# Routing steps of a query tile over 12 heads instead of 16, and an earlier mark of the largest logits

## The edit

The heads behind the last head of a tile at which its routing steps stand are changed, and in GpSimd's loop the mark for the tile before stands ahead of the first power of the current tile.

```diff
-    STATS, POWER, SCALE, RESIDUAL, STATS3, POWER3 = 2, 3, 4, 5, 6, 7
-    TURN, ROUTE, NEGATE, HIGHEST, RANK, FIND = 10, 11, 12, 13, 15, 16
+    STATS, POWER, SCALE, RESIDUAL, STATS3, POWER3 = 1, 1, 2, 2, 3, 3
+    TURN, ROUTE, NEGATE, HIGHEST, RANK, FIND = 6, 7, 8, 9, 11, 12
     END = LAST + FIND + 1
...
                 if r < TILES:
                     add_beta(r)
+                if r >= 1:
+                    mark_largest(r - 1)
+                if r < TILES:
                     power(0, r)
                 if r >= 1:
-                    mark_largest(r - 1)
                     choose_expert(r - 1)
```

## What the kernel has to compute

```python
h = jnp.concatenate([tokens(x), txt], axis=1)          # 4 x 577 rows of 128
h = h + attn(_layernorm(h))
h = h + ffn(_layernorm(h))

# attn: the scores of a head, softmax, values, projection, a second normalisation
scores = jnp.einsum('bqhk,bshk->hbqs', q, k) / np.sqrt(K)
scores = jnp.where(scores == 0, -1e9, scores)
y = projected(softmax(scores)) + bo + x
attn = (y - mu) * rsqrt(var + 1e-06) * gamma + beta

# ffn: the expert with the highest logit, times its probability
probs = softmax(xt @ Ws + bs)
out = prob_max * (gelu(xt @ W1[e] + b1[e]) @ W2[e] + b2[e])     # e = argmax(probs)
```

## Where the time went without the edit

| what | us |
|---|---|
| three runs, median | 600.33 |
| the profiled execution: time, span | 600.37, 598.8 |
| TensorE busy in 290 to 420 us (130 us of the loop) | 129.16 |
| VectorE busy in the same 130 us | 109.10 |
| last sum of a head starts (loop ends) | 508.08 |
| last mark of largest logits starts | 518.97 |
| first load of sorted rows starts | 526.76 |
| VectorE, one of each: sums of a row | 0.28 |
| ... mean and variance | 0.17 |
| ... scale, residual | 0.34 each |
| ... highest order of the marked | 0.16 |

### Profiler output for the unedited kernel

One profiled execution on the slowest core, in us unless ns is written; L12 is line 12 of the kernel. 1 busy time (PEld: TensorE's weight loads), 2 busy tenths in 40 slices (PEclk: granted clock), 3 DMA queues, 4 the chain that ended last, 5 costly groups with the idle time before them and its releaser, 6 DMA issues. The chain is left out here.

```text
span 598.8 us, 12876 instructions
## 1 busy us (share of the span) xinstructions
PE 541.2 (90%) x4058; PEld 500.7 (84%) x4058; DVE 417.3 (70%) x1182; ACT 362.2 (60%) x852; POOL 171.7 (29%) x398
## 2 busy tenths in 40 slices
PE   4897699999999999999999999999999999159983
PEld 3895469999989999999998998999999998149883
DVE  2413577988978978978798887878888886224432
ACT  3103457766766776777677677676677665226651
POOL 3101000023133133133133223223423333724433
PEclk9557899999999999999999999999999999659997
DMA  9809499610110110110110110011011100064550
GB/s 264 192 0 302 111 272 276 151 37 2 41 41 6 37 41 3 37 40 7 37 41 14 29 39 18 24 41 41 1 43 37 42 5 3 9 202 158 184 197 11
DMA packets 41678, 45.47 MB, mean 76 GB/s; under 512 B 3365, under 2 KB 32527, under 8 KB 41484
## 3 DMA queue, kind: packets, MB, share of 16 engines
q1 hardware_dynamic: 37420, 40.32, 25.3%
q0 software_dynamic: 1792, 3.15, 1.8%
q10 hardware_dynamic: 2400, 1.18, 0.8%
HBM read 12.90 MB, written 13.60 MB: 44 GB/s over the span
## 5 line engine op out<-in xcount | busy, mean ns | idle before, releaser
L1114 PE MATMUL O<-V,stage 128*128 128x128 f32 (+1 forms) x1600 | 205.6, 275 | 0.8 <-DVE y_row L821 0.8
L1114 PEld LDWEIGHTS O<-V,stage 128*128 128x128 f32 (+1 forms) x1600 | 191.1, 192 | 1.9 <-issue 1.6
L452 ACT ACTIVATE stage<-PT 128x640 f32<-128x640 f32 x160 | 112.1, 700 | 22.8 <-PE PT L1100 22.0
L444 ACT ACTIVATE prob<-stage,rmax 128x577 f32<-128x577 f32 x160 | 123.6, 772 | 3.1 <-DVE rmax L803 2.2
L796 DVE TENSOR_SCALAR stage<-SL 128x577 f32<-128x577 f32 x160 | 119.7, 748 | 4.7 <-PE SL L1089 4.3
L803 DVE CUSTOM_DVE_ANT_0 stage<-SL,stage 128x577 f32<-128x577 f32 x160 | 120.6, 754 | 1.1
L1089 PE MATMUL SL<-KHL,QS 128*128 128x290 f32 x320 | 116.8, 379 | 4.3 <-issue 4.2
L1100 PE MATMUL PT<-ident,prob 128*128 128x128 f32 (+1 forms) x800 | 115.3, 275 | 0.9 <-ACT stage L452 0.2
L821 DVE SCALAR_TENSOR_TENSOR y_row<-O,rden,y_row 128x128 f32<-128x128 f32 x160 | 56.1, 351 | 62.5 <-PE O L1114 57.4
L1100 PEld LDWEIGHTS PT<-ident,prob 128*128 128x128 f32 (+1 forms) x800 | 93.1, 142 | 3.3 <-issue 3.3
L1089 PE MATMUL SL<-KHL,QX 128*128 128x290 f32 x320 | 90.9, 298 | 0.0
(11 more groups left out here) (163 smaller groups left out, 679.1 us busy)
## 6 DMA issues: line engine op xcount, KB each, us to landing
QX<-QS SPq DMA_DIRECT2D x40, 256.0 KB, 3.7
rows_by_expert<-blank SPq DMA_DIRECT2D x8, 1254.0 KB, 13.7
V<-stage SPq DMA_DIRECT2D x25, 322.0 KB, 2.7
stage<-in_x_dram SPq DMA_DIRECT2D x12, 196.0 KB
stage<-in_L_ffn_W_dram SPq DMA_DIRECT2D x1, 2048.0 KB, 8.4
stage<-in_L_tok_W_dram SPq DMA_DIRECT2D x1, 1176.0 KB, 5.4
V<-rows_by_expert SPq DMA_DIRECT2D x17, 66.0 KB, 2.0
h_row<-in_txt_dram ACTq DMA_DIRECT2D x4, 256.0 KB, 12.7
```

The lines of the kernel that those rows point to most:

```text
L444: nc.scalar.activation(prob[:, g % 2, :], score[:, g % 2, :], ACT.Exp, bias=rmax[:, g % 2:g % 2 + 1], scale=-1.0, accum_out=den[:, g % 4:g ...
L452: nc.scalar.activation(pT[:, g % 2, :], PTf[:, 0:NT * P], ACT.Copy).then_inc(pt_evac, 1)
L1114: last = nc.tensor.matmul(O[:, 0:D], pT[0:n, g % 2, t * P:(t + 1) * P], Vt[b % 2][0:n, t, h * D:(h + 1) * D], start=(t == 0), stop=(t == NX))
```

## On the chip

New time over old: 1.0193, so slower.

The changed kernel takes 611.54 us (median of four runs, 610.27 to 612.84) against 600.09 us: a ratio of 1.0193, 95% interval 1.0159 to 1.0226. The profiled execution has 610.32 us and a span of 608.7 us, so 9.9 us more than the span before.

The account below looks back on a forecast made before the run. TensorE, busy 129.16 of 130 us, was taken to bound the loop, with VectorE's maximum barely in time, and a serial chain the end behind it. Tail -2.4 plus loop about 7 net gave 605 us, range 597.5 to 612.

Parts of the forecast that it names:

- The tail: Serial chain behind the loop: power starts earlier (1.6 us), tile 18's work leaves the way (some 0.8 us); about 2.4 us less.
- The place of the loss: Loop, step behind the next queries' low parts: VectorE's maximum comes some 1.2 us later, so TensorE's following work waits.
- The margin ahead of that wait: Step behind the low parts: maximum ends near 307.6, TensorE's values near 307.7, leaving 0.1 to 0.2 us.
- about 7 net: Whole loop: 18 tiles losing 0.4 to 0.9 us each (7 to 16 us), less returned waits; about 7 us more.
- relief of old waits: Loop: scores' existing waits for VectorE's maximum, 3.6 us in all, could be returned at most.
- One smaller gain: Step before the low parts, which the place search leaves: up to 0.3 us of the maximum's delay won back.
- VectorE's lead absorbs the crowding: Loop: VectorE's later, emptied steps absorb the added work, only the tail counts, 598 us; chance of faster 0.30.

## Afterwards

### Why the direction was right and the size too small

**Main cause.** The routing work of a tile on VectorE was put two to a step into the three steps in which VectorE has little or no room, ahead of the maximum on which the next scores and exponentials wait. (One step is one head; in the first of the three VectorE also splits off the low parts of the next tile's queries, 1.41 us.) The loop took 14.0 us more (421.4 to 435.4 us from the first to the last sum of a head), and the tail, which the change shortens, returned 2.3 us. By steps, the one in which the low parts of the next queries are made lost 9.3 us, the two behind it 3.7 and 4.1 us, and the two after these gave back 3.2 us. With all three pairs one step later, the low parts' step, which then kept the highest order alone, lost nothing (that kernel lost elsewhere and took 620.8 us in all). With sums and mean left in it and the other two pairs one step later, it lost 9.3 us again, and the step behind it, then without routing work, was 4.4 us shorter than before instead of 3.7 us longer (621.6 us in all). When only the idle handovers in the two steps behind the low parts were filled, the loop got 5.4 us back and the kernel took 606.4 us.

**The tail: forecast 2.4 us less, measured 2.33.** The prediction said that the scatter of tile 17 leaves the path and the last power starts as soon as the mean is there (1.6 us; from mean to scale it went from 2.73 to 1.14 us). It said that the rest, 0.8 us, comes from tile 18's work leaving the way: the third sums follow the residual 0.29 us sooner, and the second power follows the third mean 0.50 us sooner. It also said that the scatter of tile 18 would still stand ahead of the last mark; it ends at 530.80 and the mark starts at 530.86.

**The place of the loss: right.** The prediction had the maximum behind the low parts some 1.2 us later. In the tile that was read, from the sum of a head that opens the low parts' step to the next step's maximum it is 5.72 us (331.32 to 337.04), and 4.68 us in the kernel before (324.38 to 329.06): 1.04 us. The scores then wait 0.58 us. The margin ahead of that wait was read as 0.1 to 0.2 us; in this tile of the kernel before VectorE is idle for 0.26 us there. Of the 0.64 us that sums, mean and highest order take in the low parts' step, 0.12 us fill the handover between the zero marks and the maximum, and the other 0.52 us lengthen the step in full (3.55 to 4.07 us), as VectorE itself is the limit there. 18 such tiles make 9.4 us, and the step lost 9.3 in all.

**The step that failed: "about 7 net" in the loop; it was 14.0.** From it came the forecast of 605 us where the kernel took 611.5. The two terms that it was worked out from held, and the 7 was too small for them; a third was put at nothing.
- It priced 18 tiles at 0.4 to 0.9 us, 7 to 16 us, for the low parts' step and the one behind it. These two lost 13.0 us (9.3 and 3.7), 0.72 us a tile.
- It took off at most 3.6 us for relief of old waits, those of the scores for the maximum. The two relieved steps gave back 3.2 us. The two terms are thus 9.8 us net: about 7 was taken from the lower part of the 4 to 16 us that the two allow, without a reason given.
- It gave no price to the third pair, third sums and third mean, in the step with the first key chunk, which lost 4.1 us. With this pair moved one step on, that next step took 4.3 us more than in the changed kernel, though the place search had left it. With it the sum is 13.9 us.

One smaller gain did not come: up to 0.3 us a tile was to be won back where the place search leaves the step ahead of the low parts. VectorE's waits for the place fell from 2.5 to 0.7 us, but that step, into which the change puts the negation of the logits, got less than 0.1 us shorter over all tiles.

**The handovers are part of it.** The prediction named a handover only between sums and mean. Scale followed by residual holds VectorE 0.45 us, scale followed by the zero marks 0.26; sums followed by mean 0.33, followed by the zero marks 0.20. Filling two of the three returned 5.4 of the 14.0 us. With the three pairs alone, at their old distances and in steps without low parts, the kernel took 607.6 us against 601.0. The Trainium skill, Perfetto Trace Analysis, section DVE / Act Engine Instruction, says that VectorE signals its semaphore only once the memory has acknowledged all bytes, while a following instruction may begin its reads when the former has left the arithmetic units. By that rule, an independent successor overlaps the end of its predecessor and a dependent one doesn't; the 0.26 against 0.45 us agree.

**The other side, "VectorE's lead absorbs the crowding", did not come.** The relieved steps come after the crowded ones; they returned 3.2 of 17.1 us. GpSimd's new order, the mark ahead of the power, is not to blame: with the old order put back alone the kernel took 635.7 us in one run, as VectorE then waited 21.8 us for the mark.

**What the change is not shown to do.** The expert stage is 1.98 us shorter in the profiled run after. The last section shows that this goes with the moment at which TensorE's clock returns, and that kernels with the same tail have it at either moment.

### What to carry to other kernels

In a loop in which one engine is full, read the slack of each step by itself: VectorE was busy for 109 of 130 us and still had nothing free in the step with the low parts, where 0.64 us more work lengthened the step by 0.52. Shortening a chain of small steps helps where the chain is alone (the tail got 2.3 us shorter) and costs where it shares an engine with the loop, 20 times over; the two are to be priced apart. Two dependent short instructions belong on either side of a long one that they don't need: scale, zero marks (0.75 us), residual instead of zero marks, scale, residual gave back 3.8 us in its step.

### What the runs showed of the hardware that was not expected

TensorE's clock came back at different times after the pause behind the loop. Busy time of the engines in stretches, with the granted clock as the share of full speed behind POOL; the kernel before, whose first load of rows by the sync engine starts at 526.88:

```profile
532.00:536.00 4.00, 3.54 (x16) 2.77 (x14) 0.35 (x1) 1.48 (x6) 1.07 (x2) 0.50 0.87 301
536.00:540.00 4.00, 3.75 (x19) 3.78 (x19) 0.00 (x0) 2.44 (x10) 0.00 (x0) 0.52 0.48 177
540.00:544.00 4.00, 4.00 (x38) 4.00 (x38) 1.98 (x7) 2.65 (x11) 1.60 (x2) 1.00 0.33 116
```

The changed kernel, whose first such load starts at 538.76:

```profile
542.00:546.00 4.00, 2.72 (x11) 2.35 (x12) 0.69 (x2) 0.94 (x5) 1.44 (x4) 0.50 0.89 307
546.00:550.00 4.00, 3.56 (x25) 3.17 (x25) 0.00 (x0) 2.85 (x12) 0.34 (x1) 0.88 0.79 288
550.00:554.00 4.00, 4.00 (x38) 4.00 (x37) 1.80 (x6) 2.60 (x11) 1.30 (x2) 1.00 0.38 127
```

Before, the clock is at 0.50 (1.2 GHz) until some 13 us after the first load; in the changed kernel it is at full speed (2.4 GHz) some 8 us after it: 0.88 as the mean of 0.50 and 1.00 puts the return a quarter into the stretch, near 547.0. Ahead of it TensorE had been nearly idle in both: busy for 3.1 us of 508 to 528, and for 2.9 us of 522 to 542. The eight traces of this case fall into two groups. In four the clock returns 8.0 to 10.3 us after the first such load and the expert stage takes 70.0 to 70.2 us; in the other four it returns 12.8 to 13.6 us after it and the stage takes 71.7 to 72.3 us. The kernel with the handovers filled has the changed kernel's tail (8.56 us both) and a stage of 72.2 us (533.3 to 605.5); the one with the second halves of the pairs behind the maximum has that tail too and a stage of 70.0 us. So the 2 us go with the moment of the clock's return and not with the tail's length; what decides that moment stays open. The four runs of the changed kernel fall on two spans, 608.7 us at a mean granted clock of 0.944 and 611.1 to 611.2 us at 0.936, which would fit the same two moments.
